# More warming matmuls ahead of the first transposes, and the identity as a transfer of its own

**Profiler page.** The page is one execution under the profiler, slowest core; times in us unless marked ns, Lnnn a source line. Parts: engine busy times, 40 slices in busy tenths (PEclk is TensorE's granted clock), DMA queues, the critical chain, the costliest instruction groups (busy, mean ns, idle before and its releaser), DMA issues.

```text
span 207.7 us, 3864 instructions; the slowest of 8 cores (204.8 to 207.7 us)
## 1 busy us (share of the span) xinstructions
PE 192.7 (93%) x1420; PEld 119.8 (58%) x1420; DVE 139.6 (67%) x287; ACT 133.3 (64%) x316; POOL 54.3 (26%) x92
## 2 busy tenths in 40 slices
PE   7499989799999999989999999989899899999994
PEld 2334445443333333322559899974677647889983
DVE  2729786596976977931258888974867622876992
ACT  2225768668788798897539686752376454587750
POOL 0400000000089999700012003353060041010352
PEclk9859999999999999999999999999999999999999
DMA  6600123510932333330000090000000000006000
GB/s 113 213 0 0 55 73 74 101 58 20 270 152 101 104 103 101 105 102 3 0 0 0 5 254 0 3 0 0 0 5 0 3 0 3 0 3 205 0 0 25
DMA packets 5139, 11.69 MB, mean 56 GB/s; under 512 B 423, under 2 KB 3071, under 8 KB 4767
## 3 DMA queue, kind: packets, MB, share of 16 engines
q1 hardware_dynamic: 5121, 11.46, 18.9%
HBM read 10.67 MB, written 0.79 MB: 55 GB/s over the span
## 4 chain that ended last, share of the span: by engine, by line
PE 65%; DVE 13%; ACT 8%; POOL 6%; issue 4%; DMA 2%; POOLq 1%; DVEq 0%; ACTq 0%
PE ps L1268 10%; PE ps L1230 9%; PE ps L1201 8%; PE ps L370 7%; PE ps L388 6%; POOL acc L610 4%; DVE GL L505 2%; PE ps L322 2%; DVE mx L963 2%; DMA X<-in_x 2%; PE ps L1081 2%; PE ps L1329 2%; PE ps L1338 2%; DVE mxb L1022 1%; DVE PB L1028 1%
## 5 line engine op out<-in xcount | busy, mean ns | idle before, releaser
L963 DVE TENSOR_REDUCE mx<-ps 128x1 f32<-128x1024 f32 x40 | 47.7, 1220 | 10.0 <-PE ps L1201 9.8
L459 ACT ACTIVATE G<-ps,later 128x320 f32<-128x320 f32 (+1 forms) x64 | 27.5, 498 | 11.6 <-PE ps L370 11.0
L1268 PE MATMUL ps<-QZ,KA 98*128 98x320 bf16 x128 | 31.3, 303 | 0.2
L802 ACT ACTIVATE even<-ps 128x320 f32<-128x320 f32 x64 | 24.0, 442 | 6.6 <-PE ps L1268 6.5
L802 ACT ACTIVATE odd<-ps 128x320 f32<-128x320 f32 x64 | 24.6, 437 | 5.6 <-PE ps L1268 5.1
L505 DVE TENSOR_TENSOR GL<-G,GH 128x640 fp32r<-128x640 f32 (+1 forms) x32 | 26.3, 832 | 2.6 <-ACT GH L468 1.3
L1268 PEld LDWEIGHTS ps<-QZ,KA 98*128 98x128 bf16 x128 | 11.0, 97 | 28.2 <-ACT even L802 11.2
L1230 PE MATMUL ps<-odd,Vs 128*9 128x320 f32 x128 | 24.0, 434 | 0.0
L1230 PE MATMUL ps<-even,Vs 128*9 128x320 f32 x128 | 22.8, 435 | 0.1
L610 POOL TENSOR_TENSOR acc<-acc,yw 128x320 f32<-128x320 f32 (+1 forms) x14 | 12.4, 882 | 34.8 <-DVE yw L513 34.0
L1201 PE MATMUL ps<-KA,QZ 96*128 96x512 bf16 x64 | 18.8, 380 | 1.6 <-DVE QZ L970 0.8
(11 more groups left out here) (207 smaller groups left out, 353.5 us busy)
## 6 DMA issues: line engine op xcount, KB each, us to landing
WR<-in_ffn_w SPq DMA_DIRECT2D x8, 512.0 KB, 3.4
CB<-m_combs SPq DMA_DIRECT2D x1, 1280.0 KB, 7.8
later<-in_later SPq DMA_DIRECT2D x1, 1117.0 KB, 8.1
CB<-m_combs SPq DMA_DIRECT2D x1, 1024.0 KB, 6.0
X<-in_x SPq DMA_DIRECT2D x2, 256.0 KB, 3.5
kst<-partk SPq DMA_DIRECT2D x3, 128.0 KB
KA<-kst SPq DMA_DIRECT2D x1, 384.0 KB
halves<-in_halves SPq DMA_DIRECT2D x1, 352.0 KB, 7.1
```

Of the source, the lines that this page charges most:

```text
L459: nc.scalar.activation(G[e % 2][:, f, 0:n], ps[:, UB[f], 0:n], ACT.Gelu, bias=b1e[:, e, f:f + 1]).then_inc(S("gelu_out"), 1)
L802: nc.scalar.activation(EX[p % 2][:, s, j, :], ps[:, SB[k % 3], 0:TQ], ACT.Exp).then_inc(S("exp_done"), 1)
L963: nc.vector.tensor_reduce(mx[:, p % 2, c:c + 1], ps[:, bank:bank + 2, :].rearrange("p a n -> p (a n)"), AX, ALU.max, negate=True).then_inc ...
L1268: nc.tensor.matmul(ps[:, SB[k % 3], 0:TQ], KA[0:STACK + MAX_PARTS, p, s * P:(s + 1) * P], QZ[0:STACK + MAX_PARTS, p, j, :], start=True, st ...
```

**Old kernel.**

| what | us |
|---|---|
| median of 3 timed executions (lowest, highest) | 216.45 (209.21, 216.72) |
| the profiled execution's own time | 209.49 |
| its span, slowest of 8 cores (fastest) | 207.7 (204.8) |
| TensorE busy | 192.7 (93%) |
| VectorE busy | 139.6 (67%) |

**Computes.**

```python
x = L0_attn_a_x                                   # (2, 1024, 128)
x = x + _L0_attn_a_ref(_layernorm(x, axis=-1), w_qkv, w_proj, b_proj)
x = x + _L0_ffn_ref(_layernorm(x, axis=-1), ...)  # 8 experts, top 2
x = x + _L0_attn_b_ref(_layernorm(x, axis=-1), ...)
x = x + _L0_ffn_ref(_layernorm(x, axis=-1), ...)

def _L0_attn_a_ref(x, w_qkv, w_proj, b_proj):
    qkv = grouped_linear(x, w_qkv, None)
    ...
    attn = jax.nn.softmax(jnp.einsum('bhnd,bhmd->bhnm', q * scale, k), axis=-1)
    out = jnp.einsum('bhnm,bhmd->bhnd', attn, v)
    ...
    return grouped_linear(out, w_proj, b_proj)
```

**Modification.** The identity leaves the packed transfer `first` and gets a tile, a transfer and a semaphore of its own; this transfer is issued between those of the two halves of x. The transposes wait for it and no longer for `first`. Ahead of them stand 22 warming matmuls where there were 12. What waits for `first` otherwise (the scaling of its query weights on ScalarE) is as it was.

```diff
-FIRST = dict(ident=P, wk0=STACK, wq0=2 * STACK)
+FIRST = dict(wk0=STACK, wq0=2 * STACK)
...
-        ident, wk0 = c1["ident"], c1["wk0"]
+        ident = sb("ident", [P, P])[:, :]
+        wk0 = c1["wk0"]
...
             for i in range(2):
                 sp.dma_start(X[:, 4 * i:4 * i + 4, :], dram["x"].rearrange("(t p) c -> p t c", p=P)[:, 4 * i:4 * i + 4, :])\
                   .then_inc(S(f"x_in{i}"), 16)
+                if i == 0:
+                    sp.dma_start(ident, dram["ident"]).then_inc(S("ident_in"), 16)
             sp.dma_start(first[:, :], dram["first"]).then_inc(S("first_in"), 16)
...
             pe.wait_ge(S("warmth_set"), 1)
-            keep_warm(12)
-            pe.wait_ge(S("first_in"), 16)
+            keep_warm(22)
+            pe.wait_ge(S("ident_in"), 16)
             for t in range(2):
...
     shared = {
-        "first": pack(FIRST, dict(ident=np.eye(P, dtype=f32), wk0=...
+        "ident": np.eye(P, dtype=f32),
+        "first": pack(FIRST, dict(wk0=...
```

More of the change, by code:

```diff
@@ L1481 @@
     shared = {
-        "first": pack(FIRST, dict(ident=np.eye(P, dtype=f32), wk0=np.tile(wqkv[:, P:P + PAIR_ROWS], (1, NR)),
+        "ident": np.eye(P, dtype=f32),
+        "first": pack(FIRST, dict(wk0=np.tile(wqkv[:, P:P + PAIR_ROWS], (1, NR)),
                                   wq0=np.tile(wq[:, :, 0].reshape(P, 2, PAIR_ROWS), (1, 1, NR)).reshape(P, 2 * STACK)), f32),
```

**Forecast.** TensorE was taken to bound the kernel. The 2.9 us spread between cores 5 and 7, less the price and with some core always a little behind, left about 2: 209.49 - 2.0 = 207.5 us, range 206.2 to 215.3.

**Outcome.** Run time went up by 1.5%.

The change makes the kernel slower by 1.5%: the ratio of after to before is 1.0149, with a 95% interval of 1.011 to 1.0188.

A forecast was written before the change was run, and what follows sets the result against it.

The forecast's parts named there:

- The step that failed: First 16 us: transposes start 0.3 to 1 us later, other transfers issued about 0.5 us later; 0.4 to 0.8 us on the chain.
- behind the second half of the normed tiles: At the start: much of the delay of transposes and transfers was to hide here, leaving 0.4 to 0.8 us.
- the held clock: First 16 us: filling the idle time should keep TensorE at 2.4 GHz; cores 5 and 7 differ by 2.9 us.
- The price on top: At the start: later transposes and transfers, 0.4 to 0.8 us on the chain, taken off the 2.9 us.
- The end of the warming: On TensorE at the start: ten added matmuls of about 0.22 us each, ending between 8.0 and 8.7 us.
- every core keeps the clock: Behind the warming: the idle time is filled, which should keep every core at 2.4 GHz.
- The identity: At the first transposes: it no longer gates anything, being issued before the second half of x; no size given.
- The rival that was named: At the start: late x and weights open a new idle stretch, clock falls, price on top; about 211 us, no chance given.

**Why the prediction was wrong.**

- **The main cause.** SyncE issues one transfer after the other, about 0.5 us each. The identity's transfer takes the place of the second half of x, which goes out at 1.76 us instead of 1.2. That half then lands up to 4 us later: VectorE took it up at 6.2 to 9.7 us instead of 5.1 to 6.0. VectorE normalises no tile before it has both halves' statistics, so all of TensorE's work moves back. With the identity moved behind both halves and all 22 warming matmuls kept, the attention's last transposes, half way through the kernel, came at 98.8 us at the latest instead of 104.4. With 12 warming matmuls, no added transfer and only the half's issue held back by 0.5 us, they came at 103.8, and the kernel was 0.8% slower than before (ratio 1.0077, interval 1.0038 to 1.0116).
- **The step that failed.** The prediction saw that transfers would be issued 0.5 us later and put 0.4 to 0.8 us on the chain for it, hidden in good part "behind the second half of the normed tiles". It took a transfer issued 0.5 us later as one that lands 0.5 us later. Measured, this term was 5.5 us: with 22 warming matmuls, the transfer ahead of the second half of x moved the last transposes from 98.8 to 104.4 us. On the slowest core after, the half was taken up more than 3 us later, with a wait of 3.50 us in front of it. The prediction also missed that the first tiles stand behind the same transfer: in the order of VectorE's program, nothing hides it.
- **The clue in the trace before.** On cores 2 and 4 VectorE already waited 0.32 and 0.17 us for that half. The landing stood just at the edge, and the prediction looked only at cores 5 and 7, which had no such wait.
- **The warming, right in size at the start.** The prediction valued the held clock at 2.9 us, less a price, for a gain of about 2. With 22 warming matmuls and nothing else changed, all eight cores kept 2.4 GHz through the start, and the last core's last transposes came at 98.7 us, 2.4 us before the 101.1 of the kernel before. The price on top is counted with x on time: -2.4 for the warming, then +5.7 for the transfer (104.4 - 98.7), together the +3.3 us measured. The two do not simply add up, though. With the transfer and only 12 warming matmuls the last transposes came at 104.0 us: once x is late, the warming gains nothing. The 101.1 and 104.4 are of the result's chip and the others of another; up to this point the granted clock on both reads 1.00 from 20 us on. That the whole kernel would have gained 2 us is not shown: on the other chip it took 220.2 to 220.7 us with the warming alone and mostly 215.8 to 218.1 without it.
- **The end of the warming, right on average only.** Forecast were 8.0 to 8.7 us; measured were 7.56 to 9.06, with two of eight cores inside the forecast. TensorE then idled again, 0.4 to 2.8 us, waiting for x, and seven of eight cores fell to 1.2 GHz after all. The forecast that every core keeps the clock failed in the change; it held on all eight cores in the three kernels that had 22 warming matmuls and both halves of x issued first on their queue.
- **The identity.** As forecast, no transpose waited for it any longer. But that was worth nothing once the warming was longer: the last transposes came at 98.8 us with its own transfer behind x, and at 98.7 with the identity left where it was.
- **The rival that was named.** The prediction gave "the late second half of x and the late weights" and a clock that falls all the same as the way to a slower kernel, at about 211 us. The late half of x and the fall are what happened, at 212.3 to 212.8 us. The late weights held up the first projection on core 7 alone, by 0.67 us. The mechanism was named, and its price was set too low.

What stays open: why 0.5 us of issue become up to 4 us of landing. The DMA rows of core 0, before and then after, give busy tenths and GB/s in slices of 0.3 us from 0 to 12 us:

```profile
DMA  0000004579999799035926789899966421010000
GB/s 0 0 0 0 0 0 104 99 227 292 333 340 268 114 105 94 0 39 55 172 92 211 243 265 345 311 370 364 306 237 236 151 97 54 38 62 0 0 0 0
```

```profile
DMA  0000001699846597673567789989966641211110
GB/s 0 0 0 0 0 0 36 152 294 341 246 130 155 142 133 84 89 85 54 96 130 171 212 294 335 324 264 284 307 239 256 242 159 73 84 47 53 48 46 23
```

Before, the rate drops at about 3.9 us, when 499 KB have started and x has 524; after, it drops at about 3.3 us, with 321 KB started, so that over 200 KB of x are still to come. Summed up, packets of 611 KB had started on core 0 after by 6.0 us, more than the 590 KB (64 + 512 of 1024 bytes) of x and the identity, and yet the second half was taken up only at 9.73. So later transfers overtook a remnant of it. The trace's packet records confirm it. Of the 1152 packets of 512 bytes, which are x and the identity, 78 started behind 6.0 us, the last at 9.33, while 51 packets of `first` (1152 bytes each) had started before 6.0. Before, the last packet of x started at 4.29 us on this core and at 5.62 at the latest on any. With only the issue held back, 26 of the 1024 packets of x started behind 6.0 us on core 4, the last at 8.55. The Trainium skill, in "DMA: Bandwidth & Descriptors", section "Why a DMA increments its semaphore by 16 and not by 1", says that the DMA engines finish their shares independently and that only the full count means that all has landed; a remnant on one or a few of them would hold up the whole half. The records fit that, but don't tell on which engines the late packets ran. What makes the slow stretch, and why it catches so few packets, wasn't tried.

**What to carry to other kernels.**

A place in the order of issue has no fixed price: 0.5 us ahead of a transfer on which the whole program waits cost up to 4 us here. Put nothing ahead of the loads on which the first engine waits, and issue small constants behind them. Before counting an idle gap as filled, look on every core, not on the slowest and the fastest alone, for what else ends just beside the wait that the change takes away.

**What the runs showed of the hardware that was not expected.**

On the chip of the experiments, with the 22 warming matmuls and x on time, some cores fell to 1.2 GHz in mid-kernel, with TensorE busy nearly all the time. TensorE of core 0 with the warming alone (busy time, instructions, granted clock, DMA share, GB/s):

```profile
105.00:110.00 5.00, 5.00 (x36) 1.00 0.00 0
...
115.00:120.00 5.00, 5.00 (x29) 0.81 0.80 174
...
145.00:150.00 5.00, 4.27 (x31) 0.78 0.00 0
...
165.00:170.00 5.00, 5.00 (x54) 0.50 0.02 3
```

The row from 145 us holds 0.73 us of idle time, but so does that of the cores which stayed at 0.81. The profiled execution's cores split cleanly:

```profile
core 0: 218.3 us, clock 0.878
core 1: 211.9 us, clock 0.911
...
core 7: 218.7 us, clock 0.879
```

Three such cores (0, 4 and 7) lie 5 to 7.5 us above the other five and set the whole time. In each of six executions of the warming alone at least two cores were like this, and in six of eight with the identity behind x at least one. Four of six executions with the identity issued by ScalarE had such a core too, at a mean clock of 0.88. In nineteen executions of before on this chip no core was at 0.88; in one of 234.91 us four cores were at 0.787 to 0.862. In the seventeen executions of the three other kernels with 12 warming matmuls none was at 0.88 either; in one of 232.41 us two cores were at 0.81. On the chip of the result, after's profiled execution has no core below 0.984. So on a chip whose clock is lowered in mid-kernel, an earlier start can be lost again later. Whether the added warming or the earlier start brings the fall about was not tried.
